# The first sample's layer-0 aggregates placed ahead of TensorE's adjacency, bias-row and neighbour-check steps

**Profiler page.** How to read it: one execution, slowest core, us unless ns; L and a number is a source line. 1 busy time by engine, 2 the same in 40 slices (tenths; PEclk the granted TensorE clock), 3 DMA queues, 4 the chain that set the end, 5 groups by cost and what they waited for, 6 DMA issues and landing times.

```text
span 2926.0 us, 68155 instructions
## 1 busy us (share of the span) xinstructions
PE 2872.5 (98%) x27764; PEld 2045.5 (70%) x27764; DVE 2134.2 (73%) x5596; ACT 1667.6 (57%) x3554; POOL 790.4 (27%) x917
## 2 busy tenths in 40 slices
PE   6899999999999999999999999999999999999988
PEld 5567777767767767767767767767767667767666
DVE  3677877777877777877777877777777777777764
ACT  2456656556656656656656656656656655655633
POOL 2223222323222333222322222323222323222321
PEclk9999999999999999999999999999999999999999
DMA  3011011011011101011101011101011101011000
GB/s 81 24 36 43 24 45 45 33 35 45 24 45 44 37 31 45 23 45 45 38 30 44 23 45 45 38 30 45 23 45 45 37 31 44 23 45 38 30 23 30
DMA packets 58840, 109.89 MB, mean 38 GB/s; under 512 B 5568, under 2 KB 41408, under 8 KB 58528
## 3 DMA queue, kind: packets, MB, share of 16 engines
q1 hardware_dynamic: 58032, 104.61, 10.9%
q0 software_dynamic: 496, 0.92, 0.3%
HBM read 88.21 MB, written 17.30 MB: 36 GB/s over the span
## 4 chain that ended last, share of the span: by engine, by line
PE 94%; DVE 2%; DMA 1%; ACT 1%; issue 1%; POOL 0%; SPq 0%; POOLq 0%; DVEq 0%; ACTq 0%
PE ps L962 20%; PE ps L1069 17%; PE ps L968 11%; PE ps L1095 8%; PE ps L998 8%; PE ps L1128 8%; PE ps L1104 8%; PE ps L1018 8%; PE ps L948 4%; PE ps L1007 2%; PE ps L1115 1%; PE ps L956 1%; DMA hT<-r_dram 1%; DVE pA L746 0%; DVE stats L634 0%
## 5 line engine op out<-in xcount | busy, mean ns | idle before, releaser
L452 ACT COPY hT<-ps 128x1024 f32<-128x1024 f32 x128 | 129.6, 1012 | 431.9 <-PE ps L948 431.9
L746 DVE SCALAR_TENSOR_TENSOR pA<-qT,gval,adjT 128x512 f32<-128x512 f32 x248 | 202.6, 856 | 208.8 <-DMA hT<-r_dram 208.1
L384 POOL TENSOR_TENSOR qx<-qx,xc 128x512 f32<-128x512 f32 x128 | 174.6, 1364 | 647.5 <-ACT qx L524 647.5
L1069 PEld LDWEIGHTS ps<-vals,pA 128*64 128x64 f32 x8192 | 253.9, 139 | 53.1 <-issue 52.8
L1069 PEld LDWEIGHTS ps<-vals,pB 128*64 128x64 f32 x8192 | 249.3, 138 | 59.0 <-issue 59.0
L443 ACT ACTIVATE hn<-xc,nb,rstd 128x256 f32<-128x256 f32 x384 | 202.5, 595 | 140.4 <-DVE nb L651 140.4
L359 POOL TENSOR_SCALAR rstd<-mv 128x4 f32<-128x4 f32 x160 | 37.2, 232 | 880.7 <-DVE mv L643 880.7
L1069 PE MATMUL ps<-vals,pA 128*64 128x65 f32 x8192 | 265.4, 223 | 5.9 <-DVE pA L746 5.9
L1069 PE MATMUL ps<-vals,pB 128*64 128x65 f32 x8192 | 267.0, 224 | 1.0 <-DVE pB L746 1.0
L962 PE MATMUL ps<-wgat,hT 128*128 128x264 f32 x1024 | 255.0, 393 | 0.4 <-ACT hT L452 0.4
L1095 PE MATMUL ps<-qx,qT 64*128 64x512 f32 x1024 | 250.5, 615 | 1.5 <-ACT qx L548 0.9
(11 more groups left out here) (147 smaller groups left out, 6097.3 us busy)
## 6 DMA issues: line engine op xcount, KB each, us to landing
qT<-r_dram SPq DMA_DIRECT2D x64, 512.0 KB, 4.0
hT<-r_dram SPq DMA_DIRECT2D x64, 512.0 KB, 4.9
x_in<-in_x SPq DMA_DIRECT2D x32, 512.0 KB, 3.9
out_x<-xc SPq DMA_DIRECT2D x32, 512.0 KB, 3.0
pX<-in_adj SPq DMA_DIRECT2D x1, 1024.0 KB, 7.2
r_dram<-growT SPq DMA_DIRECT2D x64, 8.0 KB, 1.4
pX<-in_L_gnn_W SPq DMA_DIRECT2D x2, 256.0 KB, 4.7
pA<-in_L_gnn_a POOLq DMA_DIRECT2D x8, 64.0 KB, 7.4
```

The lines of the kernel that those rows point to most:

```text
L746: last = nc.vector.scalar_tensor_tensor(out=gat_p[s][h % 2][:, t, :], in0=row, scalar=gval[s][:, 1, t, h:h + 1], in1=adjT[:, t, :], op0=AL ...
L1069: last = nc.tensor.matmul(ps[lo:hi, BANK[f"G{g}.{h}"], t * DV:(t + 1) * DV], gat_p[s][h % 2][:, j, t * P + lo:t * P + hi], vals[s][:, j, h ...
```

**Starting point.**

| what | value |
|---|---|
| median of three runs | 2933.38 us |
| the profiled execution, its span | 2927.78 us, 2926.0 us |
| TensorE matmul busy | 2872.5 us, 98% of the span |
| VectorE, ScalarE, GpSimd busy | 73%, 57%, 27% |
| TensorE's share of the chain that ended last | 94% |
| mean granted TensorE clock | 0.996 |

**Computes.**

```python
h = relu(layernorm(x)); x = x + L0(h)    # one head:  e = lrelu(h1 h2^T); masked softmax; relu(att @ h3)
h = relu(layernorm(x)); x = x + L1(h)    # GAT, 4 heads of 64: e = lrelu(src_i + dst_j); elu(att @ q)
h = relu(layernorm(x)); x = x + L2(h)    # QKV, 4 heads of 64, Wo and its bias, layernorm
h = relu(layernorm(x)); x = x + L3(h)    # GAT, 4 heads of 64, elu
```

**Patch.** Two lists change, VectorE's and TensorE's, both in `first`. TensorE now does the four aggregates right behind the transposes of the weights, each behind the copy of its own weights; then it waits for ScalarE's four reads of the result (`agg0_norm` 4), and does adjacency, bias row and neighbour check after that. The wait for `setup_ok` 6 ahead of the aggregates becomes one for 5 ahead of layer 1's transposes and one for 6 ahead of `q_rows` 2. On VectorE the reciprocals of the row sums come ahead of `neighbours`, the statistics of layer 1's norm behind `bias_out` and `least_neighbours`, and `poison` and `adjacency_out` behind `shift_of_norm`. Every instruction is still there.

```diff
@@ VectorE, first
-                weights_out0(a, 2); weights_out0(a, 3); neighbours(); bias_out(); least_neighbours(); poison()
-                adjacency_out(); inverse_sum0(a); statistics(a, 1); mean_and_variance(a, 1); shift_of_norm(a, 1)
+                weights_out0(a, 2); weights_out0(a, 3); inverse_sum0(a); neighbours(); bias_out(); least_neighbours()
+                statistics(a, 1); mean_and_variance(a, 1); shift_of_norm(a, 1); poison(); adjacency_out()
@@ TensorE, first
-                pT0_act.wait(pe, a, 2); adjacency(); pT0_dve.wait(pe, a); bias_row(); poison()
-                pe.wait_ge(setup_ok, 6); aggregate0(a, 0); aggregate0(a, 1); aggregate0(a, 2); aggregate0(a, 3)
-                idle_turns(6, 23); transposed(a, 1, 0); transposed(a, 1, 1); transposed(a, 1, 2); transposed(a, 1, 3)
-                idle_turns(6, 4); q_rows(a, 1, 0); q_rows(a, 1, 1); q_rows(a, 1, 2); q_rows(a, 1, 3)
-                gat_max_across(a, 1); gat_max_spread(a, 1); gat_rows(a, 1)
+                aggregate0(a, 0); pT0_act.wait(pe, a, 2); aggregate0(a, 1); pT0_dve.wait(pe, a); aggregate0(a, 2)
+                pT0_dve.wait(pe, a, 2); aggregate0(a, 3); agg0_norm.wait(pe, a, 4); adjacency(); bias_row(); poison()
+                idle_turns(6, 23); pe.wait_ge(setup_ok, 5); transposed(a, 1, 0); transposed(a, 1, 1)
+                transposed(a, 1, 2); transposed(a, 1, 3); idle_turns(6, 4); q_rows(a, 1, 0); q_rows(a, 1, 1)
+                pe.wait_ge(setup_ok, 6); q_rows(a, 1, 2); q_rows(a, 1, 3); gat_max_across(a, 1); gat_max_spread(a, 1)
+                gat_rows(a, 1)
                 pe.wait_ge(setup_ok, SETUP)
```

**After the run.** New time over old: 0.9968, so close to no change.

The changed kernel takes 2922.82 us (median of 9 runs, 2917.32 to 2925.33), the kernel before 2931.8 us in the same rounds (9 runs, 2927.61 to 2934.24): 9.0 us less. The ratio of the two is 0.9968, with a 95% interval from 0.9958 to 0.9979, so it is faster by more than 0.2% in its middle and by 0.21% at the least. The profiled execution took 2922.89 us, near the median; that of before took 2927.78 us, the low end of its runs. Of 26 later executions of the kernel before, the 14 with a mean granted clock of 0.993 or 0.994 took 2930.98 us or more and the 12 with 0.995 or 0.996 took 2930.9 us or less, so its first trace is of one of the quicker ones, while both traces of the changed kernel are not of its three quickest (2917.32 to 2918.05 us, at 0.996 or 0.997).

The account below looks back on a forecast made before the run. The head was taken as latency-bound, with TensorE setting the pace behind it; earlier, shorter aggregates less what is given back put layer 1's transposes at 54.9 instead of 62.7 us: 8 us less, 2925.4 us, range 2921.5 to 2930 us.

Parts of the forecast that it names:

- The aggregates' start, 7.9 us earlier: Layer 0's aggregates of the first sample on TensorE: start at about 35.4 us instead of 43.30 us, 7.9 us earlier.
- The aggregates shorter at full clock, by 1.7 us: Same aggregates: the 4.70 us at granted clock 0.64 become 3.0 us, ending near 42.6 us instead of 52.2 us.
- What is given back on the way to the statistics: ScalarE's four reads (1.7 us) delay adjacency and bias row until 47.4 us; statistics start at 48.1 instead of 55.77 us.
- The idle turns hold the transposes, not the statistics: Idle turns (5.30 us) hold TensorE until about 53.7 us; layer 1's transposes end near 54.9 us instead of 62.7 us.
- The adjacency's copy out of the way: On VectorE, the adjacency's copy, now behind the shift, ends at about 54.7 us, before it is needed.
- The head's gain reaches the end nearly whole: Behind the head TensorE sets the pace, so the head's saving reaches the end nearly whole: 8 us less.
- The way to a slower kernel, the clock staying low through the aggregates: Clock at 1.2 GHz from the new gaps through the next slot's opening: costs about 16 us, 2941 us; slower, chance 0.05.

**Why the prediction was right.**

The change moved layer 0's aggregates of the first sample ahead of the adjacency, the bias row and the neighbour check, and the prediction gave it 8 us, 2925.4 us; 2922.82 us was measured, 9.0 us less than before. Of the 2.6 us between the two times, 1.6 us is the starting point: the kernel before stood at 2933.38 us in the median of three runs and at 2931.8 us in that of nine. The main cause is the aggregates' earlier start, 43.30 us before and 35.06 us after.

*The aggregates' start, 7.9 us earlier.* Right: 35.06 us instead of 43.30 us, 8.2 us, of which 0.3 us had arisen ahead of the weights' transposes. This is the main cause. When the changed kernel was made to wait 4.49 us ahead of them, the first slot, with which the pipeline of samples begins (VectorE's first L746), opened 7.58 us later, all of the wait and of the longer aggregates that came with it. The median rose by 4.3 us only: in that kernel's trace the clock falls less further on, and the slot's first part and the last 150 us are together 3.7 us shorter.

*The aggregates shorter at full clock, by 1.7 us.* Right in kind and nearly in size: 6.92 us against 8.88 us, at a granted clock of 1.00 against 0.81 over the whole of them. Two more traces of the kernel before had them at 9.82 and 9.67 us, so the part is 2 to 2.9 us. With idle turns (matmuls whose results nobody reads) in the gaps of the kernel before and nothing moved, they took 7.17 us, and the first slot opened 1.6 to 3.0 us earlier: that much is the clock, the other 7.3 us need the rest of the change, the earlier start above all. The Trainium skill, "TensorE: Matmul & The Clock Gate", section "HAM oscillation — how this bites in real kernels", tells of the same loss where TensorE waits and then starts its next work cold; the traces here agree, with 0.64 granted for 4.70 us right behind the gap of 2.64 us in the kernel before, 1.00 where that gap was filled, and 0.71 behind the gap of 4.49 us that a wait had made in the changed kernel.

*What is given back on the way to the statistics.* Right in kind, too large in size. The step put the statistics at 48.1 us, 7.7 us earlier; they came at 47.10 us, 8.7 us earlier. The sum up to here was 1.0 us too late: 0.6 us of it because the aggregates ended at 41.98 us and not 42.6 us, and 0.4 us because what is given back was mis-sized. ScalarE's four reads took 1.57 us and not 1.7 us, the bias row was done at 46.53 us and not 47.4 us, and the bias addition and the minimum took 0.62 us and not 0.7 us. The wait for ScalarE's reads can't be left out, as the adjacency's transposes write the banks that ScalarE reads. The Trainium skill, "PSUM — Partial Sum Buffer", section "PSUM bank collisions raise a hardware error", asks for a semaphore between engines on one bank; no run here shows what happens without it. What the wait costs is in the trace: TensorE idle for 1.72 us.

*The idle turns hold the transposes, not the statistics.* Right: they end at 52.77 us (forecast 53.7 us), and the eight transposes then run through in 0.89 us, where before they took 2.16 us, following ScalarE's writes at a granted clock of 0.54. They end at 53.66 us, 9.0 us earlier than before.

*The adjacency's copy out of the way.* Right, and it is worth more than the prediction's one sentence lets one think: with the copy and the neighbour check back ahead of the statistics on VectorE, and TensorE's new order kept, 3.6 us of the first slot's 8.9 us were lost, and the median was 2924.97 us against 2921.49 us. So up to the first slot TensorE's order brings about 5.3 us and VectorE's 3.6 us on top, counted from the first trace of before.

*The head's gain reaches the end nearly whole.* The steady part bears it out: 2663.04 us before and 2663.18 us after from the first slot's 16 matmuls of L968 to the same group of transposes near the end. The medians are in line with it, 9.0 us and in later rounds 9.7 us, against 8.9 us at the opening of the first slot; that 9.0 and 8.9 agree so well is in part luck, since with two more traces of the kernel before the head's gain is 10.1 to 10.3 us. The spans of the first two traces differ by 4.9 us only. Where the clock is lower, 1.9 us are given back in the first slot (0.51 granted from 100.3 to 103.8 us) and 2.3 us in the last 150 us, and in a second trace of the changed kernel again; that the change causes this isn't shown. The traced execution of the kernel before is also 4.0 us under its median, and that of the changed kernel is at its median. What executions of the kernel before at its median lose, and where, no trace shows, and so it stays open how the medians come to the full 9 us.

*The way to a slower kernel, the clock staying low through the aggregates.* It didn't happen: the new gap is 1.72 us, behind the aggregates, and the granted clock stayed at 1.00 from 35 to 62.8 us (in a second trace it was 0.97 in the last 8.1 us of these). The next slot's opening did run at half clock (0.50 from 62.8 to 73 us), but so it had before (0.52 from 71 to 81.4 us). The risk was real, but the 16 us put on it had no rows behind them: with a gap of 4.49 us ahead of them the aggregates took 10.0 us, 3.1 us more.

**What to carry to other kernels.**

Where one item is in flight and the chain hops between engines, list for every step when its operands are there, and put all that has no reader yet behind the steps that the chain needs, on the engine that computes it and on the one that copies it out; here the second half alone was worth 3.6 of 8.9 us. Price a gap of TensorE with the work behind it: a step moved up by 4.5 us opened the first slot 7.6 us earlier, as the gap had also halved the clock for part of what followed, though only 4.3 us of it reached the median. For gains of a few microseconds, compare a stretch between two places that both traces have, as whole spans mix it with the clock's falls elsewhere, and take more than one trace of each kernel: three of the kernel before differed by 1.3 us in the very stretch that was changed.

**What the runs showed of the hardware.**

The rows fit a clock of TensorE that is granted in two levels, full and half (1.00 and rows near 0.50, such as 62.80:73.00 in the changed kernel, thus 2.4 and 1.2 GHz). Idle time of 1.72 us in the middle of work left it at 1.00. Idle time of 2.64 us, the last part of 5.3 us in which TensorE had worked for 0.52 us, was followed by 0.64 for the next 4.7 us; 4.49 us was followed by 0.71 over the next 10.1 us, and 3.1 us were lost. Not expected was that it falls in busy stretches too, and in the same place in both traces of the changed kernel: at 100.30:103.80, in which TensorE was busy for all of 3.50 us, behind a stretch (92 to 100 us) in which it had been busy for 5.25 of 8 us. The kernel before has the same instructions there with the same idle time ahead of them (0.67, 0.78 and 1.51 us, to 0.01 us) and kept 1.00 from 108 to 118 us, so these gaps alone don't decide it; what does, the runs don't show.
